# One product per query chunk with a mask 128 to 512 wide, and all head pairs written out

## The chip, the cores and the metric

The kernel runs on one core of a Trainium2 chip. The metric is device time in microseconds (us) of one execution. Engines are named as in the profile: PE is TensorE's matrix multiply and PEld its weight load, DVE is VectorE, ACT is ScalarE, POOL is GpSimd, and SP is SyncE, which issues most of the DMA transfers. PSUM is the memory of eight banks into which PE writes; one bank holds 512 numbers in each of 128 partitions.

## The reference, cut to what matters

One transformer layer: a layer norm, attention over 2 batches of 2048 tokens with 16 heads of 16 columns, a second layer norm and residual, then a mixture of experts. Only attention's scores matter here:

```python
scores = jnp.einsum('bhqd,bhkd->bhqk', qh, k_rec) / math.sqrt(d)
t = jnp.arange(s, dtype=jnp.float32)
decay = jnp.exp(-LAMBDA_DECAY * jnp.abs(t[:, None] - t[None, :]))
scores = scores * decay[None, None, :, :]
attn = jax.nn.softmax(scores, axis=-1)
out = jnp.einsum('bhqk,bhkd->bhqd', attn, v_rec)
```

The decay depends on the distance of query and key. For queries after the key it is a factor of the query times a factor of the key, and for queries before the key it is the inverse pair of factors. So it can be multiplied into queries and keys before the product, in two variants that the kernel calls FALL (right where the query comes after the key) and RISE (right where it comes before).

## The kernel before, in words

The program has three parts: a prologue (`prologue`: first norm, projections for the first heads), attention (`attention`), and the rest of the layer (`layer`: output projection, router, experts). The change lies in attention, with one load in the prologue. A second attention for large scores stands behind a branch and does not run here.

Attention takes 32 heads (2 batches of 16) one after the other. A head has 16 key tiles of 128 keys; a key tile meets 2048 queries, which are 4 chunks of 512. Scores of one key tile come in two halves of 1024 queries, that is two PSUM banks each. Three such halves have room (banks 0 to 5, `half_of`), so PE may write a half only when ACT has read the half three places before it: `scores` (L740) waits for `exp_done`. The other two banks hold the sums of the values, one per head in turn.

What each engine does in a head, in the order of its own program:
- PE: `scores` (L752) writes a half, and `products` (L764) adds the tile of two places earlier, probabilities times values, into the sums. Chunks of even and odd number use different rows of the array, so two score products stand side by side. The order is scores of the first half, products, scores of the second half, next tile. Once per head PE transposes the sums of the head before (L771).
- DVE: `mask` (L638) multiplies the 128 columns in which queries and keys are the same tokens, where FALL is right for one side only, by a mask, in place in PSUM. `read_far` (L646) takes one chunk of eight of the tiles ("far" tiles, numbers 0 to 3 and 12 to 15), so far away that a short series serves for its exponential; POOL finishes it (L604, L607). Once per head DVE copies the sums (L670) and divides (L675, L680).
- ACT: the exponential of each half (L841), 1024 wide, or 512 where DVE has the other chunk. The half that holds the tile's own tokens waits for `masked`.

Tiles are taken in the order 4, 0, 5, 1, 6, 2, 7, 3, 8, 12, 9, 13, 10, 14, 11, 15 (`MIXED`). The half with the tile's own tokens comes second in a far tile and first in another (`own_at`). So the halves repeat every two tiles; they are called here A (own half of a far tile), B (own half of the next tile), N (that tile's other half) and F (first half of the next far tile). PE's row is A, B, products, N, F, products, and eight such cycles make a head.

Within the own chunk the tile's keys stand at place `kt % 4` of four. `score_pieces` cuts the chunk there: RISE for queries before the tile, FALL from the tile on. A tile at place 0 has four products of 512 columns; at places 1 to 3 it has five, two of them 128 and 384 or 256 and 256 wide. A head has 16 x 4 + 12 = 76 score products.

`pairs` (L530) runs heads in pairs: the first pair, then a hardware loop of three turns with three pairs each (heads 2 to 19), then six pairs written out. The even head of each of the first twelve pairs also prepares later heads ("preparation"): two projections on PE and L657 to L666 on DVE.

Of the kernel before, what the change touches and what calls it, by code (L numbers as in the profile page):

```python
# [10 lines left out]
ALU = mybir.AluOpType  # L11
# [4 lines left out]
P = 128  # L16
# [4 lines left out]
DECAY = 0.01  # L21
# [89 lines left out]
def diagonal_masks(small):  # L111

    return carve(small, 1840, P), carve(small, 1968, P)


def chunk_at(c):
# [63 lines left out]
def prologue(nc, io, sem, ident, xT, V_all, decay, small, w_qk, w_unit, K_st, Q_st, work, ps, halves_dram, **_):  # L180
# [39 lines left out]
    with nc.Block() as block:  # L220
        @block.sync
        def _(sp):
            sp.dma_start(ident[:, :], io["c_ident"]).then_inc(ident_in, 16)
            for dst, name in ((w_k, "L0_attn_W_k"), (w_v, "L0_attn_W_v"), (w_dn, "L0_attn_W_down_kv"), (w_q, "L0_attn_W_q")):
                sp.dma_start(dst, rows(io[name])).then_inc(w_in, 16)
            sp.dma_start(w_uk[0:LAT], io["L0_attn_W_up_k"]).then_inc(w_in, 16)
            sp.dma_start(w_uv[0:LAT], io["L0_attn_W_up_v"]).then_inc(w_in, 16)
            def load_block(n):
                if n >= 4:
                    sp.wait_ge(xn_ready, n - 3)  # L230
                sp.dma_start(xin[n % 4], x_dram[n]).then_inc(x_in[n % 4], 16)

            for n in range(4):
                load_block(n)
            for r in range(P // STRIP):
                for sign in range(2):
                    sp.dma_start(decay[STRIP * r:STRIP * (r + 1), sign, :], io["c_decay"][sign]).then_inc(dec_in, 16)
            for mask, dst in enumerate(diagonal_masks(small)):
                sp.dma_start(dst, io["c_diag"][mask]).then_inc(dec_in, 16)
            for n in range(4, NB):  # L240
                load_block(n)
            for k in range(2 * QC):
                sp.wait_ge(prep_sb, k + 1)
                c, which = divmod(k, 2)
                store_halves(sp, halves_dram, part, slice(0, P), c, which, parts_out[which])

                if k in (2, 5, 6):
                    load_first_queries(sp, Q_st, halves_dram, max(0, k - 4), stack_in)
                elif k in (3, 4):
                    load_first_keys(sp, K_st, halves_dram, 0, k - 3, stack_in)  # L250
            sp.wait_ge(parts_out[0], 2 * 16 * QC)
            load_first_queries(sp, Q_st, halves_dram, QC - 1, stack_in)
            sp.wait_ge(parts_out[1], 2 * 16 * QC)
            sp.wait_ge(w_in, 6 * 16)
            sp.wait_ge(dec_in, 10 * 16)
            sp.wait_ge(stack_in, 16 * (4 * QC + 8))

        @block.gpsimd
# [28 lines left out]
        def _(dve):  # L287
# [22 lines left out]
            for n in range(NB):  # L310
                dve.wait_ge(x_in[n % 4], 16 * (n // 4 + 1))
                for j in range(CT):
                    i = nc.vector.bn_stats(bn[:, n, j], xin[n % 4][:, j])
                i.then_inc(stats, 1)
                dve.wait_ge(stats, n + 1)
                for j in range(CT):
                    i = nc.vector.bn_aggr(mv[:, n, j], bn[:, n, j])
                i.then_inc(aggr, 1)
                dve.wait_ge(aggr, n + 1)
                nc.vector.tensor_scalar(neg_mean[:, n], mv[:, n, :, 0], -1.0, None, ALU.mult)  # L320
                nc.vector.tensor_scalar(ve[:, n], mv[:, n, :, 1], LN_EPS, None, ALU.add).then_inc(var_eps, 1)
                if n == 1:
                    dve.wait_ge(eff_ps, 1)
                    nc.vector.tensor_copy(w_qk[:, 1], ps[:, 2, :].rearrange("p (k n) -> p k n", k=KD))
                    nc.vector.tensor_copy(w_veff, ps[:, 3, :].rearrange("p (k n) -> p k n", k=KD)).then_inc(eff_sb, 1)
                if n >= 3:
                    if n == 3:
                        dve.wait_ge(dec_in, 10 * 16)
                    prepare(n - 3)
            for k in range(NB - 3, 2 * QC):  # L330
                prepare(k)
# [100 lines left out]
def attention(nc, sem, ident, xT, V_all, decay, small, w_qk, w_unit, K_st, Q_st, work, ps, attn_dram, halves_dram, first_block, late_keys, **_):  # L432
# [4 lines left out]
    att = carve(work, 11776, KT, 2 * HD)  # L437
    split = carve(work, 12288, 2, CH)
    part = carve(work, 13312, 2, 2, 2, CH)
    dmask, _ = diagonal_masks(small)  # L440
    rden = carve(small, 256, CT, QC)
    bound = carve(small, 928, 2)
    bound_new = carve(small, 930, 2)
# [6 lines left out]
    names = ("vg w proj_ps proj_free prep_link prep_sb sc_ps masked exp_done pv_done o_sb oT_ps rden_sb att_sb far_read far_sq far_sb").split()  # L450
    s_ = {n: sem("a_" + n) for n in names}
    s_.update(att_out=sem("a_att_out"), stk0=sem("a_stk0"), stk1=sem("a_stk1"), out0=sem("a_out0"), out1=sem("a_out1"))
    bd_all, bd_link, flag, far_link = sem("a_bd_all"), sem("a_bd_link"), sem("a_flag"), sem("a_far_link")
    wait = lambda eng, name, v: eng.wait_ge(s_[name], v + PRIME)
    prime = lambda eng, *ns: [eng.sem_inc(s_[n], PRIME) for n in ns]

# [6 lines left out]
    PREPS = 2 * (NPAIR - PPU)  # L463
    chunk = lambda c: slice(c * CH, (c + 1) * CH)

    def cut(lo, hi):

        while lo < hi:
            end = min(hi, (lo // CH + 1) * CH)
            yield lo, end  # L470
            lo = end

    def score_pieces(kt, half):

        a, z = half * HALF, (half + 1) * HALF
        own = kt * P
        for lo, hi in cut(a, min(z, own)):
            yield lo, hi - lo, RISE
        for lo, hi in cut(max(a, own), z):
            yield lo, hi - lo, FALL  # L480

    RING = 3
    NFAR = 2 * (KT // 4)
# [20 lines left out]
    def own_at(kt):  # L504

        return 0 if first_half(kt) == kt * P // HALF else 1

    def half_of(turn, s, k):

        return 2 * ((turn * NHALF + 2 * s + k) % (ACC // 2))  # L510
# [10 lines left out]

        return n * NSTEP + s - 2

    def own_block(turn, s, kt):

        at = kt * P % HALF
        bank = half_of(turn, s, own_at(kt)) + at // CH
        return ps[:, bank, at % CH:at % CH + P]

    def pairs(eng, pair):  # L530

        pair(0, True, True, False, 0)
        with eng.Fori(1, 1 + 3 * RING, RING) as it:
            for j in range(RING):
                pair(it + j, True, False, False, (1 + j) % RING)
        for it in range(1 + 3 * RING, NPAIR - 1):
            pair(it, it < NPAIR - PPU, False, False, it % RING)
        pair(NPAIR - 1, False, False, True, (NPAIR - 1) % RING)

    with nc.Block() as block:  # L540
        @block.sync
# [42 lines left out]
        def _(pool):  # L584
# [11 lines left out]
            def far_probs(turn, n, s, order):  # L596

                kt = order[s]
                if kt not in FAR_CHUNK:
                    return  # L600
                done = n * NFAR + far_before(order, s) + 1
                p = probs[:, probs_of(turn, s), chunk(FAR_CHUNK[kt])]
                wait(pool, "far_read", done)
                nc.gpsimd.tensor_tensor(p, p, p, ALU.mult).then_inc(s_["far_sq"], 1)  # L604
                wait(pool, "far_sq", done)
                pool.sem_inc(far_link, 1)
                nc.gpsimd.tensor_scalar(p, p, 0.5, 0.5, ALU.mult, ALU.add).then_inc(s_["far_sb"], 1)  # L607

            def pair(it, prep, first, last, third):
# [21 lines left out]
        def _(dve):  # L631
# [3 lines left out]
            def mask(turn, n, s, kt):  # L635

                wait(dve, "sc_ps", n * NHALF + 2 * s + own_at(kt) + 1)
                nc.vector.tensor_tensor(own_block(turn, s, kt), own_block(turn, s, kt), dmask, ALU.mult).then_inc(s_["masked"], 1)  # L638

            def read_far(first, turn, n, s, kt):  # L640

# [78 lines left out]
        def _(pe):  # L720
# [19 lines left out]
            def scores(first, turn, n, s, k, order, far):  # L740
                par = turn % 2
                kt = order[s]
                half = half_at(kt, k)
                if not (first and halves_done(n, s, k) <= 0):
                    wait(pe, "exp_done", halves_done(n, s, k))
                if far or 2 * s + k < 3:
                    far_read(first, n, s, k, order)
                for q0, w, a in score_pieces(kt, half):
                    c = q0 // CH
                    tile = slice(c % 2 * TILE_ROWS, (c % 2 + 1) * TILE_ROWS)  # L750
                    at = c // 2 * CH + q0 % CH
                    m = nc.tensor.matmul(ps[:, half_of(turn, s, k) + c % 2, q0 % CH:q0 % CH + w],  # L752
                                         K_st[tile, par, a, kt * P:(kt + 1) * P], Q_st[tile, par, a, at:at + w], start=True, stop=True)
                m.then_inc(s_["sc_ps"], 1)

            def products(turn, n, s, order, far):
# [1792 lines left out]
def constants():  # L2549
# [2 lines left out]
    decay = np.exp(np.array([-DECAY, DECAY])[:, None, None] * np.broadcast_to(t, (STRIP, S)))  # L2552
    s, q = np.arange(P)[:, None], np.arange(P)[None, :]
    diag = np.where(s > q, np.exp(-2 * DECAY * (s - q)), 1.0)
    pack = lambda v: np.ascontiguousarray(v, dtype=np.float32).view(np.uint32)[:, ::2] >> 16 | np.ascontiguousarray(v, dtype=np.float32).view(np.uint32)[:, 1::2]
    above = s < q
    e = np.arange(NE)
    line = np.concatenate([e, e * S, e * P, np.arange(NT), (e[None, :] <= e[:, None]).reshape(-1)])
    route = np.concatenate([pack(above).view(np.float32), pack(np.ones((P, P))).view(np.float32), np.tile(line, (P, 1)).astype(np.float32)], axis=1)
    out = {"c_ident": np.eye(P), "c_decay": decay, "c_diag": np.stack([diag, diag.T]), "c_route": route, "c_zero": np.zeros((P, D))}  # L2560
    return {k: np.ascontiguousarray(v, dtype=np.float32) for k, v in out.items()}


# [15 lines left out]
```

## Time and profile before

| | |
|---|---|
| median of 3 runs (lowest, highest) | 1452.78 us (1446.84, 1455.47) |
| profiled execution: time, span in the trace | 1457.08 us, 1453.1 us |
| mean granted PE clock, as a share of 2.4 GHz | 0.956 |
| busy: PE, ACT, DVE, POOL | 1307.9, 1059.6, 711.9, 624.5 us |
| busy: score products L752, value products L764 | 422.8, 551.4 us |
| busy: exponentials L841, masks L638 | 866.0, 150.6 us |
| all DMA | 212.00 MB |

Attention stands between about 82 and 1081 us of the span. A group's busy time counts overlapping instructions once, so count times mean can be more than busy. PE's records of a product in full float32 come in twos. "Idle before" is the time in which an engine did nothing ahead of such an instruction, with what ended it.

### The profile page before, as it was taken

The numbers are of one execution on the slowest core, as the hardware profiler recorded it, in microseconds if no ns is written. First come the engines' busy times: TensorE is split into PE (matmuls) and PEld (weight loads), VectorE is DVE, ScalarE is ACT, GpSimd is POOL, SyncE is SP. The second block draws the span as 40 slices with busy tenths as digits, with TensorE's granted clock in tenths as the row PEclk, the third lists the DMA queues.
The fourth block names the chain that finished last, engine by engine and source line by source line (L and its number), as shares of the span: only waits on it lengthen the run. The fifth ranks groups of instructions, "written<-read, shape, count | busy, mean of one in ns | idle before, by whom it ended". The sixth has DMA issues, their size and how long they took to land. (4 is left out here: it accounts for less than half of the span.)

```text
span 1453.1 us, 27412 instructions
## 1 busy us (share of the span) xinstructions
PE 1307.9 (90%) x8496; PEld 582.6 (40%) x8497; DVE 711.9 (49%) x1948; ACT 1059.6 (73%) x1419; POOL 624.5 (43%) x745
## 2 busy tenths in 40 slices
PE   7879999999999999999999999999987867889881
PEld 4623333333333333333333333333335546657541
DVE  5525535454453535445354443333324566685754
ACT  4558898987989888898988899999953534544532
POOL 2525444443445444444444444444202543333574
PEclk9979999999999999999999999999988987999996
DMA  7775566654566655556665566546962224457843
GB/s 195 252 179 132 136 153 159 128 146 109 134 152 147 158 119 145 124 124 160 143 161 103 145 126 134 105 97 135 244 127 73 91 91 153 160 189 225 248 126 106
DMA packets 141170, 212.00 MB, mean 146 GB/s; under 512 B 56864, under 2 KB 102816, under 8 KB 132768
## 3 DMA queue, kind: packets, MB, share of 16 engines
q1 hardware_dynamic: 134496, 192.86, 53.6%
q0 software_dynamic: 6144, 16.79, 3.6%
q8 instruction: 77, 1.26, 0.4%
q14 instruction: 69, 0.57, 0.1%
q10 hardware_dynamic: 384, 0.52, 0.1%
HBM read 147.19 MB, written 67.11 MB: 147 GB/s over the span
## 5 line engine op out<-in xcount | busy, mean ns | idle before, releaser
L841 ACT ACTIVATE work<-ps 128x1024 f32<-128x1024 f32 (+1 forms) x1024 | 866.0, 928 | 139.4 <-DVE ps L638 109.2
L764 PE MATMUL ps<-work 128*32 128x512 f32 x4096 | 551.4, 611 | 4.3 <-POOL work L607 3.6
L752 PE MATMUL ps<-Q_st,K_st 64*128 64x512 f32 (+3 forms) x2432 | 422.8, 423 | 33.6 <-ACT work L841 14.3
L604 POOL TENSOR_TENSOR work<-work 128x512 f32<-128x512 f32 x248 | 257.9, 1040 | 413.5 <-DVE work L646 413.5
L752 PEld LDWEIGHTS ps<-Q_st,K_st 64*128 64x128 f32 x2432 | 225.0, 185 | 515.8 <-ACT work L841 259.9
L646 DVE TENSOR_SCALAR work<-ps 128x512 f32<-128x512 f32 x248 | 171.2, 690 | 286.5 <-PE ps L752 286.1
L638 DVE TENSOR_TENSOR ps<-ps,small 128x128 f32<-128x128 f32 x512 | 150.6, 298 | 261.7 <-PE ps L752 254.9
L607 POOL TENSOR_SCALAR work<-work 128x512 f32<-128x512 f32 x248 | 154.3, 622 | 49.1 <-POOL work L604 49.1
L764 PEld LDWEIGHTS ps<-work 128*32 128x32 f32 x4096 | 82.1, 108 | 128.5 <-issue 73.5
L2219 POOL DMA_INDIRECT xT<-y_dram,decay x64 | 65.5, 1023 | 62.8 <-DMA xT<-y_dram,decay 27.7
L2201 POOL DMA_INDIRECT xs_dram<-part,decay x64 | 66.5, 1039 | 56.2 <-DMA xs_dram<-part,decay 24.7
L2378 PE MATMUL ps<-stack,work 128*128 x384 | 55.1, 291 | 0.0
L2378 PEld LDWEIGHTS ps<-stack,work 128*128 128x128 f32 x384 | 50.5, 205 | 0.9 <-issue 0.9
L726 PE MATMUL ps<-xT,w_unit 128*128 (+1 forms) x96 | 47.6, 619 | 0.0
L2348 PE MATMUL ps<-decay,work 128*128 128x256 f32 x128 | 34.6, 425 | 11.9 <-DVE work L2427 11.9
L2434 DVE COPY work<-ps 128x512 f32<-128x512 f32 x48 | 33.1, 689 | 23.3 <-PE ps L2360 22.7
L2360 PE MATMUL ps<-ident,work 128*128 128x128 f32 x192 | 32.3, 294 | 12.4 <-DVE work L2434 10.9
L2285 ACT ACTIVATE work<-work,small 128x256 f32<-128x256 f32 x32 | 16.9, 590 | 34.4 <-POOL small L2227 34.3
L2396 PE MATMUL ps<-stack,work 64*128 x96 | 36.5, 463 | 5.1 <-ACT work L2277 4.2
L589 POOL COPY work<-V_all 128x256 f32 (+1 forms) x32 | 12.6, 397 | 63.2 <-PE ps L764 62.4
L2263 ACT ACTIVATE decay<-ps 128x128 f32<-128x128 f32 x48 | 13.2, 276 | 36.2 <-PE ps L2378 36.1
L2272 ACT COPY small<-stack 64x256 f32 x48 | 19.3, 402 | 27.7 <-PE ps L2397 27.3
(184 smaller groups left out, 1149.9 us busy)
## 6 DMA issues: line engine op xcount, KB each, us to landing
K_st<-halves_dram SPq DMA_DIRECT2D x248, 256.0 KB, 5.5
halves_dram<-work SPq DMA_DIRECT2D x64, 512.0 KB, 3.9
Q_st<-halves_dram SPq DMA_DIRECT2D x248, 128.0 KB, 5.8
work<-xs_dram SPq DMA_DIRECT2D x96, 128.0 KB, 2.6
y_dram<-work SPq DMA_DIRECT2D x48, 256.0 KB, 2.8
work<-in_L_attn_x SPq DMA_DIRECT2D x16, 512.0 KB, 7.3
attn_dram<-work SPq DMA_DIRECT2D x16, 256.0 KB, 6.9
work<-attn_dram SPq DMA_DIRECT2D x8, 512.0 KB, 4.5
```

The lines of the kernel that those rows point to most:

```text
L604: nc.gpsimd.tensor_tensor(p, p, p, ALU.mult).then_inc(s_["far_sq"], 1)
L607: nc.gpsimd.tensor_scalar(p, p, 0.5, 0.5, ALU.mult, ALU.add).then_inc(s_["far_sb"], 1)
L638: nc.vector.tensor_tensor(own_block(turn, s, kt), own_block(turn, s, kt), dmask, ALU.mult).then_inc(s_["masked"], 1)
L646: nc.vector.tensor_scalar(probs[:, probs_of(turn, s), chunk(c)], ps[:, half_of(turn, s, 0) + c % 2], SCALE, 1.0, ALU.mult, ALU.add).then_i ...
L726: m = nc.tensor.matmul(ps[:, bank], w_unit[:, which, k], xT[:, k, at:at + CH] if isinstance(at, int) else xT[:, k, bass.ds(at, CH)], start ...
L752: m = nc.tensor.matmul(ps[:, half_of(turn, s, k) + c % 2, q0 % CH:q0 % CH + w], K_st[tile, par, a, kt * P:(kt + 1) * P], Q_st[tile, par, a ...
L764: m = nc.tensor.matmul(ps[STRIP * c:STRIP * (c + 1), ACC + par], Vg[:, par, kt], probs[:, probs_of(turn, s), chunk(c)], start=s == 0, stop ...
L841: nc.scalar.activation(probs[:, probs_of(turn, s), chunks[0] * CH:(chunks[-1] + 1) * CH], src, ACT.Exp, scale=SCALE).then_inc(s_["exp_done ...
L2201: nc.gpsimd.indirect_dma_start(xs_dram[r // 4], bass.IndirectOffsetOnAxis(ap=at, axis=0), xn[r % 2][:, j], None).then_inc(put_done[r % 2][ ...
L2219: nc.gpsimd.indirect_dma_start(yg[n % 2][:, j, i], None, y_dram[b], bass.IndirectOffsetOnAxis(ap=at, axis=0)).then_inc(fetched(n, j, i), 16)
L2378: m = nc.tensor.matmul(ps[:, GU[g % 2], at:at + P], xsT[:, g % 2, k, a], w_gu[:, k * NE * P:(k + 1) * NE * P][:, bass.ds(experts[i][a], P) ...
L2396: nc.tensor.matmul(ps[:, DOWN[0], 0:D], hT[0:MR, g % 2], w_dr[0:MR, bass.ds(experts[i][0] * 2, D)], start=True, stop=True)
```

## The change

Four edits: every score product is 512 wide, and the own chunk is taken with FALL as a whole; the mask covers the own chunk from its first column to the end of the tile's own tokens, so 128, 256, 384 or 512 columns for places 0 to 3, from one constant of 128 x 512 that replaces the two of 128 x 128; the loop over pairs is written out in Python, so all 16 pairs stand in the program; POOL's extra semaphore step between its two far instructions goes.

```diff
+def wide_mask(small):
+
+    return carve(small, 400, CH)
...
-            for mask, dst in enumerate(diagonal_masks(small)):
-                sp.dma_start(dst, io["c_diag"][mask]).then_inc(dec_in, 16)
+            sp.dma_start(wide_mask(small), io["c_wide"]).then_inc(dec_in, 16)
...
-    def score_pieces(kt, half):
-
-        a, z = half * HALF, (half + 1) * HALF
-        own = kt * P
-        for lo, hi in cut(a, min(z, own)):
-            yield lo, hi - lo, RISE
-        for lo, hi in cut(max(a, own), z):
-            yield lo, hi - lo, FALL
+    def decay_of(kt, c):
+
+        return FALL if c >= kt // CT else RISE
...
+    def own_chunk(turn, s, kt):
+
+        width = (kt % CT + 1) * P
+        return ps[:, half_of(turn, s, own_at(kt)) + kt // CT % 2, 0:width], wide[:, CH - width:]
 
     def pairs(eng, pair):
 
-        pair(0, True, True, False, 0)
-        with eng.Fori(1, 1 + 3 * RING, RING) as it:
-            for j in range(RING):
-                pair(it + j, True, False, False, (1 + j) % RING)
-        for it in range(1 + 3 * RING, NPAIR - 1):
-            pair(it, it < NPAIR - PPU, False, False, it % RING)
-        pair(NPAIR - 1, False, False, True, (NPAIR - 1) % RING)
+        for it in range(NPAIR):
+            pair(it, it < NPAIR - PPU, it == 0, it == NPAIR - 1, it % RING)
...
-                pool.sem_inc(far_link, 1)
...
-                nc.vector.tensor_tensor(own_block(turn, s, kt), own_block(turn, s, kt), dmask, ALU.mult).then_inc(s_["masked"], 1)
+                own, mended = own_chunk(turn, s, kt)
+                nc.vector.tensor_tensor(own, own, mended, ALU.mult).then_inc(s_["masked"], 1)
...
-                for q0, w, a in score_pieces(kt, half):
-                    c = q0 // CH
+                for c in (2 * half, 2 * half + 1):
+                    a = decay_of(kt, c)
...
+    before = np.arange(P - CH, P)[None, :]
+    wide = np.where(s > before, np.exp(-2 * DECAY * (s - before)), 1.0)
```

PE's program in the first head of the mixed order, from the scores of tile 1's own half to those of tile 2's own half (L752 are scores, L764 value products, L771 the transposes), before:

```order
L752 MATMUL ps<-Q_st,K_st 128x128
L752 MATMUL ps<-Q_st,K_st 128x384
L752 MATMUL ps<-Q_st,K_st 128x512 x2
L752 MATMUL ps<-Q_st,K_st 128x256 x2
L764 MATMUL ps<-work 32x512 x4
L752 MATMUL ps<-Q_st,K_st 128x512 x2
L771 MATMUL ps<-ident,work 128x128 x4
L752 MATMUL ps<-Q_st,K_st 128x512 x2
L764 MATMUL ps<-work 32x512 x4
L752 MATMUL ps<-Q_st,K_st 128x256 x2
```

The same place after (scores are now L737, value products L749, transposes L756):

```order
L737 MATMUL ps<-Q_st,K_st 128x512 x4
L749 MATMUL ps<-work 32x512 x4
L737 MATMUL ps<-Q_st,K_st 128x512 x2
L756 MATMUL ps<-ident,work 128x128 x4
L737 MATMUL ps<-Q_st,K_st 128x512 x2
L749 MATMUL ps<-work 32x512 x4
```

Six score products in front of the first value products became four, and nothing changed its place.

DVE's program there, from tile 0's far chunk to the mask of tile 7, before (L646 reads the far chunk, L638 masks, L670 copies the sums, L675 and L680 divide them):

```order
L646 TENSOR_SCALAR work<-ps 128x512
L638 TENSOR_TENSOR ps<-ps,small 128x128 x2
L670 COPY work<-ps 128x512
L646 TENSOR_SCALAR work<-ps 128x512
L638 TENSOR_TENSOR ps<-ps,small 128x128 x2
L646 TENSOR_SCALAR work<-ps 128x512
L638 TENSOR_TENSOR ps<-ps,small 128x128
L675 RECIPROCAL small<-ps 128x16
L680 TENSOR_TENSOR work<-ps,small 128x4x4x16
L638 TENSOR_TENSOR ps<-ps,small 128x128
```

After (masks are L624, the far chunk L632, the copy L656, the division L661 and L666):

```order
L632 TENSOR_SCALAR work<-ps 128x512
L624 TENSOR_TENSOR ps<-ps,small 128x128
L624 TENSOR_TENSOR ps<-ps,small 128x256
L656 COPY work<-ps 128x512
L632 TENSOR_SCALAR work<-ps 128x512
L624 TENSOR_TENSOR ps<-ps,small 128x256
L624 TENSOR_TENSOR ps<-ps,small 128x384
L632 TENSOR_SCALAR work<-ps 128x512
L624 TENSOR_TENSOR ps<-ps,small 128x384
L661 RECIPROCAL small<-ps 128x16
L666 TENSOR_TENSOR work<-ps,small 128x4x4x16
L624 TENSOR_TENSOR ps<-ps,small 128x512
```

The instructions stand in the same order; the masks have their new widths.

## Rows read from the trace of the kernel before

**Rows 1.** Busy time by stretch: two heads with preparation, one head without; columns named.
```profile
core 0: us, PE busy (x) PEld busy (x) DVE busy (x) ACT busy (x) POOL busy (x), PEclk, DMA share, GB/s
717.50:779.50 62.00, 60.95 (x428) 21.25 (x424) 29.98 (x68) 54.18 (x65) 28.01 (x36) 1.00 0.60 142
900.40:928.80 28.40, 28.38 (x213) 9.99 (x209) 11.34 (x27) 26.77 (x33) 13.63 (x18) 1.00 0.60 123
```

**Rows 2.** TensorE in time order, one head; start us, us, engine, line, operation.
```profile
896.87 0.85 PE L752 MATMUL ps<-Q_st,K_st 64*128 64x512 f32 x5
...
899.40 1.07 PE L764 MATMUL ps<-work 128*32 128x512 f32 x8
900.40 0.78 PE L752 MATMUL ps<-Q_st,K_st 64*128 64x128 f32 x6
...
903.12 0.50 PE L752 MATMUL ps<-Q_st,K_st 64*128 64x512 f32 x2
903.55 1.07 PE L764 MATMUL ps<-work 128*32 128x512 f32 x8
904.54 0.73 PE L752 MATMUL ps<-Q_st,K_st 64*128 64x256 f32 x6
...
907.93 0.91 PE L752 MATMUL ps<-Q_st,K_st 64*128 64x384 f32 x5
908.76 1.06 PE L764 MATMUL ps<-work 128*32 128x512 f32 x8
909.76 0.74 PE L752 MATMUL ps<-Q_st,K_st 64*128 64x512 f32 x4
910.43 1.07 PE L764 MATMUL ps<-work 128*32 128x512 f32 x8
```

**Rows 3.** All engines in time order, the same head's first cycle.
```profile
897.41 0.65 DVE L638 TENSOR_TENSOR ps<-ps,small 128x128 f32<-128x128 f32 x2 [0.73 <-PE ps L752]
...
898.63 0.62 POOL L607 TENSOR_SCALAR work<-work 128x512 f32<-128x512 f32 x1 [0.20 <-POOL work L604]
...
900.99 0.54 DVE L638 TENSOR_TENSOR ps<-ps,small 128x128 f32<-128x128 f32 x2 [0.88 <-PE ps L752]
...
901.33 1.02 ACT L841 ACTIVATE work<-ps 128x1024 f32<-128x1024 f32 x1 [0.24 <-DVE ps L638]
```

**Rows 4.** All engines in time order, a wait of TensorE for ScalarE.
```profile
797.36 2.43 ACT L841 ACTIVATE work<-ps 128x1024 f32<-128x1024 f32 x3 [0.70 <-DVE ps L638]
...
798.43 0.55 PE L752 MATMUL ps<-Q_st,K_st 64*128 64x512 f32 x3 [0.22 <-ACT work L841]
```

**Rows 5.** Groups of instructions, shapes apart; count, busy us, mean ns, idle before.
```profile
L841 ACT ACTIVATE work<-ps 128x1024 f32<-128x1024 f32 x776 | 747.2, 1028 | 124.6 <-DVE ps L638 109.2 <-PE ps L752 2.3
...
L638 DVE TENSOR_TENSOR ps<-ps,small 128x128 f32<-128x128 f32 x512 | 150.6, 298 | 261.7 <-PE ps L752 254.9
...
L657 DVE TENSOR_TENSOR work<-ps,decay 128x512 f32<-128x512 f32 x24 | 16.5, 689 | 1.1
...
L680 DVE TENSOR_TENSOR work<-ps,small 128x256 f32<-128x256 f32 x32 | 13.6, 425 | 2.0
```

**Rows 6.** VectorE's copy, once per head, in three stretches; duration, first and last start.
```profile
L670 DVE COPY work<-ps x19: 680/681/682, 150.6 to 717.6; 128x512 f32<-128x512 f32 x19
...
L670 DVE COPY work<-ps x5: 681/681/682, 717.6 to 841.2; 128x512 f32<-128x512 f32 x5
...
L670 DVE COPY work<-ps x7: 681/681/681, 841.2 to 1011.6; 128x512 f32<-128x512 f32 x7
```

**Rows 7.** TensorE, then ScalarE, at the loop's first jump back.
```profile
335.30 0.50 PE L752 MATMUL ps<-Q_st,K_st 64*128 64x512 f32 x2 [2.70 <-issue]
...
336.17 1.02 ACT L841 ACTIVATE work<-ps 128x1024 f32<-128x1024 f32 x1 [2.17 <-DVE ps L638]
```

**Rows 8.** The page's transfers by line: KB each, us to landing.
```profile
work<-in_L_attn_x SPq DMA_DIRECT2D x16, 512.0 KB, 7.3
```

More of the change, by code:

```diff
@@ L254, in _ @@
             sp.wait_ge(w_in, 6 * 16)
-            sp.wait_ge(dec_in, 10 * 16)
+            sp.wait_ge(dec_in, 9 * 16)
             sp.wait_ge(stack_in, 16 * (4 * QC + 8))
@@ L327, in _ @@
                     if n == 3:
-                        dve.wait_ge(dec_in, 10 * 16)
+                        dve.wait_ge(dec_in, 9 * 16)
                     prepare(n - 3)
@@ L439, in attention @@
     part = carve(work, 13312, 2, 2, 2, CH)
-    dmask, _ = diagonal_masks(small)
+    wide = wide_mask(small)
     rden = carve(small, 256, CT, QC)
@@ L452, in attention @@
     s_.update(att_out=sem("a_att_out"), stk0=sem("a_stk0"), stk1=sem("a_stk1"), out0=sem("a_out0"), out1=sem("a_out1"))
-    bd_all, bd_link, flag, far_link = sem("a_bd_all"), sem("a_bd_link"), sem("a_flag"), sem("a_far_link")
+    bd_all, bd_link, flag = sem("a_bd_all"), sem("a_bd_link"), sem("a_flag")
     wait = lambda eng, name, v: eng.wait_ge(s_[name], v + PRIME)
@@ L464, in attention @@
     chunk = lambda c: slice(c * CH, (c + 1) * CH)
[L466 to L471, printed above, removed]
-    def score_pieces(kt, half):
-        a, z = half * HALF, (half + 1) * HALF
-        own = kt * P
-        for lo, hi in cut(a, min(z, own)):
-            yield lo, hi - lo, RISE
-        for lo, hi in cut(max(a, own), z):
-            yield lo, hi - lo, FALL
+    def decay_of(kt, c):
+        return FALL if c >= kt // CT else RISE
     RING = 3
@@ L522, in tiles_done @@
         return n * NSTEP + s - 2
[L524 to L528, printed above, removed]
+    def own_chunk(turn, s, kt):
+        width = (kt % CT + 1) * P
+        return ps[:, half_of(turn, s, own_at(kt)) + kt // CT % 2, 0:width], wide[:, CH - width:]
     def pairs(eng, pair):
-        pair(0, True, True, False, 0)
-        with eng.Fori(1, 1 + 3 * RING, RING) as it:
-            for j in range(RING):
-                pair(it + j, True, False, False, (1 + j) % RING)
-        for it in range(1 + 3 * RING, NPAIR - 1):
-            pair(it, it < NPAIR - PPU, False, False, it % RING)
-        pair(NPAIR - 1, False, False, True, (NPAIR - 1) % RING)
+        for it in range(NPAIR):
+            pair(it, it < NPAIR - PPU, it == 0, it == NPAIR - 1, it % RING)
     with nc.Block() as block:
@@ L747, in scores @@
                     far_read(first, n, s, k, order)
-                for q0, w, a in score_pieces(kt, half):
-                    c = q0 // CH
+                for c in (2 * half, 2 * half + 1):
+                    a = decay_of(kt, c)
                     tile = slice(c % 2 * TILE_ROWS, (c % 2 + 1) * TILE_ROWS)
-                    at = c // 2 * CH + q0 % CH
-                    m = nc.tensor.matmul(ps[:, half_of(turn, s, k) + c % 2, q0 % CH:q0 % CH + w],
-                                         K_st[tile, par, a, kt * P:(kt + 1) * P], Q_st[tile, par, a, at:at + w], start=True, stop=True)
+                    m = nc.tensor.matmul(ps[:, half_of(turn, s, k) + c % 2], K_st[tile, par, a, kt * P:(kt + 1) * P],
+                                         Q_st[tile, par, a, half * CH:(half + 1) * CH], start=True, stop=True)
                 m.then_inc(s_["sc_ps"], 1)
@@ L2559, in constants @@
     route = np.concatenate([pack(above).view(np.float32), pack(np.ones((P, P))).view(np.float32), np.tile(line, (P, 1)).astype(np.float32)], axis=1)
-    out = {"c_ident": np.eye(P), "c_decay": decay, "c_diag": np.stack([diag, diag.T]), "c_route": route, "c_zero": np.zeros((P, D))}
+    out = {"c_ident": np.eye(P), "c_decay": decay, "c_diag": np.stack([diag, diag.T]), "c_wide": wide, "c_route": route, "c_zero": np.zeros((P, D))}
     return {k: np.ascontiguousarray(v, dtype=np.float32) for k, v in out.items()}
```

## The prediction

> **What bounds the kernel now.** I read the busy times by stretch first. Without preparation a head takes 28.40 us, and in it PE has work for 28.38 and ACT for 26.77 [rows 1]. So two engines are nearly full at once, and a third, DVE, at 11.34 us, stands in the path between them: whatever lengthens DVE's step may lengthen the head though DVE is idle more than half of the time.
>
> Then PE's row in time order, to see what a cycle (A, B, products, N, F, products) consists of. An uncut pair of halves takes 0.67 us from its start to the products behind it (909.76 to 910.43), and the products take 1.00 (908.76 to 909.76) [rows 2]. So PE's floor for a cycle is 2 x (0.67 + 1.00) = 3.34 us. A cut pair takes up to 0.83 (907.93 to 908.76) [rows 2]; the 0.16 between them are what PE pays for the additional pieces there.
>
> Third, the path from engine to engine around one A. A's scores start at 896.87, its mask at 897.41: 0.54 [rows 2, 3]. The mask takes 0.30 [rows 5]. In the next cycle the mask starts at 900.99 and the exponential at 901.33, 0.34 later, so 0.04 lie between the mask's end and ACT [rows 3]. The exponential takes 1.02 [rows 3]. F needs the place that A held: with three halves of room it comes three places later. Where PE really waited for ACT, it started at 798.43 after an exponential from 797.36 on, 1.07, that is 0.05 after its end [rows 4]. A half alone takes 0.43 until the products start (903.12 to 903.55) [rows 2], and these 1.00, and then the next A starts. The loop is closed: 0.54 + m + 0.04 + 1.02 + 0.05 + 0.43 + 1.00 = 3.08 + m, where m is the mask of A. With m = 0.30 it is 3.38, as good as PE's floor of 3.34. The kernel is balanced on both, and ACT's idle time says the same from its side: 109.2 of its 124.6 us before wide exponentials end with a mask [rows 5].
>
> **The change part by part.**
>
> *Fewer products.* 12 of 76 score products of a head go. PE's floor for a head is seven cycles of 3.34 and the one with the transposes, 4.10 (below): 27.5 us, where it takes 28.4. At most 0.9 us a head are to be had, if nothing else is late next. Matmul busy time, which I used for "full", is called a bad measure of how near TensorE is to its limit by the Trainium skill ("Perfetto Trace Analysis", section "Identifying the Most-Contended Engine"); it asks for the busy share of the weight loads instead, which is 9.99 of 28.40 us here, 35% [rows 1]. By that rule PE has room and taking products away gives nothing; by the rows a cut pair is up to 0.16 us longer than an uncut one with no gap behind it. The trace disagrees, and I go by the rows; by the rule the first rival below would have no chance at all.
>
> *Wider masks.* A mask of 128 columns takes 298 ns. The nearest rows for more are the division, 256 columns from PSUM, 425 ns, and the projection's scaling, 512 columns from PSUM, 689 ns [rows 5]. Both write to the work space and not to PSUM, so they bound by likeness only; below, a mask could stay at 0.30 whatever its width, and above, it could be as dear per column as the first 128 (1.19 for 512). The ends are far apart: with 0.30 throughout a head by the loop below would be 27.9 us and the kernel near 1427, with 1.19 it would be 31.2 and the kernel near 1531. I take the line through the three rows, which are of the same engine and read the same memory: 0.30, 0.43, 0.56, 0.69. A place-3 tile's mask is then 0.39 longer, the mean over four places 0.20, a head's 16 masks 3.1.
>
> What of it lies on the path is the loop above. A's tiles in a head are 0, 1, 2, 3, 12, 13, 14, 15, so m takes each width twice, and a cycle becomes 3.38, 3.51, 3.64 or 3.77, all over PE's floor of 3.34: the loop sets the pace, no longer PE. Two cycles have their own limit. In the first of a head the products at 899.40 start 0.15 after POOL's far chunk ends (898.63 + 0.62) [rows 2, 3]; POOL is held up there by work for the next head, and I leave that cycle at its 3.53 (896.87 to 900.40). In the second, 4.14 long (900.40 to 904.54), the transposes stand before F, which starts at 903.12, 2.72 after A [rows 2]; the loop asks for 0.54 + 0.43 + 0.04 + 1.02 + 0.05 = 2.08 there, so the wider mask is hidden and 4.14 falls to 4.10 by the uncut pair. The head: 3.53 + 4.10 + 3.64 + 3.77 + 3.38 + 3.51 + 3.64 + 3.77 = 29.34 us. Against 28.40 that is +0.94, from a change that gives PE less to do. The mask of B costs nothing: it is done while ACT is still at A's exponential (1.02).
>
> Behind a mask DVE's queue holds the far chunk's reading, the copy and the division. In a head without preparation DVE has 17 us of room, so these are not late. In a head with preparation the second half is DVE's to pace, and growth there may come through whole or be lost in waits for the projections; I carry the same 0.94 for those 12 heads, between -0.9 (PE's saving alone) and +3.1 (all of DVE's growth). Heads 0 and 31, with another order or without far chunks, I take alike. 32 x 0.94 = +30 us.
>
> *Pairs written out.* The copy that each head has once gives the pace of three stages [rows 6]: in the loop 18 heads take 717.6 - 150.6 = 567.0 us, 63.0 a pair; the next two pairs, the same work written out, 123.6, 61.8 a pair. The loop jumps back twice, and at the first of them PE stands still for 2.70 us with no semaphore to wait for and ACT for 2.17 [rows 7]. Written out, nine pairs at 61.8 save 10.8 us. The heads from 717.6 on run without such stops, so I expect straight code to be fetched in time in the rest as well; if it isn't, this saving goes to nothing.
>
> *The rest.* One constant of 256 KB in place of two of 64 KB goes ahead of the input blocks 4 to 7 on SP's queue. A block of 512 KB lands in 7.3 us [rows 8], so 128 KB more are up to 1.8 us by its rate; the blocks before it and their norms cover that, and I count zero. POOL's step of a semaphore goes between two instructions on an engine with half its time free: zero.
>
> **Sum.** Profiled execution 1457.1 + 30 - 10.8 = 1476. That execution was 4.3 above the median of the runs, 1452.8, which gives 1472. My loop adds up waits that need not all meet, and it leaves out overlaps of 0.02 to 0.05 us between one engine's instructions; that would take up to 0.05 from a cycle, 2 us or more from attention as a whole. I say 1471.
>
> **Rivals.**
> - *PE keeps the pace, the masks are hidden* (faster). Place: the wait of ACT for A's mask. It would need the loop to be shorter than PE's 3.34, so m under 0.26 on average; masks that hardly grow with width, or an exponential of A that starts late only because PE is late, would do it. For it: PE is at 28.38 of 28.40. Against it: even the narrowest mask makes 3.38. Price: -0.9 x 32 - 10.8 = -40, 1413. If half of the growth is hidden, the two mask terms cancel and only the loop's 10.8 remains: 1442.
> - *The loop over engines is right and part of it hidden in heads with preparation* (no change). There PE and DVE wait for each other already; if these 12 heads stay as they are, 20 x 0.94 - 10.8 = +8, 1461; if the other heads are milder as well, about 1455.
> - *Writing out brings nothing* (slower still): fetches of code cost elsewhere what the jumps cost now. +30: 1483.
> - *DVE's queue decides in heads with preparation* (slower still): all 3.1 us of growth in 12 heads, 12 x 2.2 = 26 more: 1497.
>
> **How the numbers follow.** A change of under 0.5%, 7.3 us, can't be told from none here: 1445.5 to 1460. Forecast 0.66, with its own range from 1463 to 1480; first rival 0.08; hidden in part 0.13, half of it under 1460; no gain by writing out 0.07; DVE's queue 0.06. From 1458 to 1483 about 0.8 are held. Faster 0.07, the same 0.09, slower 0.84.
>
> **What would show it.** Right: heads without preparation take 29.1 to 29.5 us, PE has gaps in front of F that end with ACT's exponential, ACT waits longer for masks than 109 us in all, masks of 512 columns take about 0.69 us, cycles lengthen with the place of A's tile, uncut pairs take 0.67 everywhere, and no stop of over 2 us is left between heads. Wrong: heads of 27.5 us with PE full (the masks are hidden), or masks that take much more or less than the line, or new stops of PE that end with nothing.

## The result and the profile after

The changed kernel takes 1469.41 us (median of 4 runs, 1466.26 to 1470.41), the kernel before 1454.12 in the same comparison: 1.0107 times as long, 95% interval 1.0063 to 1.0151. That is +15.3 us, with an interval from +9 to +22. 1471 was predicted, from 1452.8.

The heads, by the copy that DVE makes once per head (columns as in [rows 6]; L656 is L670 of before), in the same three stages:

```profile
L656 DVE COPY work<-ps x19: 678/680/682, 154.9 to 727.6; 128x512 f32<-128x512 f32 x19
...
L656 DVE COPY work<-ps x5: 678/680/681, 727.6 to 854.9; 128x512 f32<-128x512 f32 x5
...
L656 DVE COPY work<-ps x7: 680/680/681, 854.9 to 1031.8; 128x512 f32<-128x512 f32 x7
```

A head without preparation takes (1031.8 - 854.9) / 6 = 29.48 us, against 28.40. A pair with preparation takes 63.65 in the second stage, against 61.8, and the same 63.6 in the first, where 63.0 stood with the loop: the stops at its ends are gone. From the first of these copies to the last, 28 heads, it is 876.9 against 861.0, +15.9.

Busy time in two heads with preparation and in one without, as [rows 1]:

```profile
727.60:791.20 63.60, 61.95 (x404) 18.50 (x400) 35.33 (x67) 54.04 (x65) 27.77 (x36) 1.00 0.59 137
913.50:943.00 29.50, 29.21 (x200) 8.77 (x203) 14.21 (x28) 26.90 (x33) 13.67 (x18) 1.00 0.57 118
```

In a head without preparation PE has 200 instructions in place of 213 and is shown busy for 29.21 us, longer than before: its records overlap, and waits hide in the overlap (shown with e3 and in the account of the prediction below). Its granted clock is 2.4 GHz throughout, so no time went there.

The groups that answer to [rows 5] (L826 the exponentials, L624 the masks):

```profile
L826 ACT ACTIVATE work<-ps 128x1024 f32<-128x1024 f32 x776 | 748.6, 1026 | 140.7 <-DVE ps L624 133.1 <-PE ps L749 1.6
...
L624 DVE TENSOR_TENSOR ps<-ps,small 128x512 f32<-128x512 f32 x128 | 88.9, 694 | 42.4 <-PE ps L737 42.4
L624 DVE TENSOR_TENSOR ps<-ps,small 128x384 f32<-128x384 f32 x128 | 72.0, 563 | 71.7 <-PE ps L737 71.7
L624 DVE TENSOR_TENSOR ps<-ps,small 128x256 f32<-128x256 f32 x128 | 55.2, 431 | 51.3 <-PE ps L737 47.1
L624 DVE TENSOR_TENSOR ps<-ps,small 128x128 f32<-128x128 f32 x128 | 38.1, 298 | 76.0 <-PE ps L737 75.6
```

The masks take 0.298, 0.431, 0.563 and 0.694 us, where 0.30, 0.43, 0.56 and 0.69 stood in the prediction. ACT waits for them 133.1 us instead of 109.2.

PE's row in one head (columns as in [rows 2]; L737 scores, L749 value products):

```profile
912.56 0.90 PE L737 MATMUL ps<-Q_st,K_st 64*128 64x512 f32 x4
...
916.06 0.79 PE L737 MATMUL ps<-Q_st,K_st 64*128 64x512 f32 x4
...
920.22 0.73 PE L737 MATMUL ps<-Q_st,K_st 64*128 64x512 f32 x4
...
921.88 1.05 PE L737 MATMUL ps<-Q_st,K_st 64*128 64x512 f32 x4
922.86 1.07 PE L749 MATMUL ps<-work 128*32 128x512 f32 x8
923.86 0.49 PE L737 MATMUL ps<-Q_st,K_st 64*128 64x512 f32 x2
924.57 0.50 PE L737 MATMUL ps<-Q_st,K_st 64*128 64x512 f32 x2 [0.22 <-ACT work L826]
...
927.67 0.87 PE L737 MATMUL ps<-Q_st,K_st 64*128 64x512 f32 x4
...
931.12 0.82 PE L737 MATMUL ps<-Q_st,K_st 64*128 64x512 f32 x4
...
934.63 0.92 PE L737 MATMUL ps<-Q_st,K_st 64*128 64x512 f32 x4
...
938.27 1.00 PE L737 MATMUL ps<-Q_st,K_st 64*128 64x512 f32 x4
...
942.03 0.91 PE L737 MATMUL ps<-Q_st,K_st 64*128 64x512 f32 x4
```

The rows at 912.56, 916.06, 920.22, 923.86, 927.67, 931.12, 934.63, 938.27 and 942.03 are starts of A. The eight cycles take 3.50, 4.16, 3.64, 3.81, 3.45, 3.51, 3.64 and 3.76; predicted were 3.53, 4.10, 3.64, 3.77, 3.38, 3.51, 3.64 and 3.77. In the group from 921.88 the products start only 0.98 later, where an uncut pair of before took 0.67: there F waits for the exponential of an A with a mask of 384. In the next one B waits (924.57).

### The profile page after: what moved, and what is told of

Same layout as the page of the kernel before. It is cut to its first block and busy times, and to the rows that moved or that the text cites. A ratio compares the mean times of both kernels' runs of the same rounds, so it can differ in the third digit from the quotient of the medians.

```text
span 1464.3 us, 23834 instructions
## 1 busy us (share of the span) xinstructions
PE 1313.0 (90%) x8112; PEld 531.3 (36%) x8113; DVE 798.4 (55%) x1948; ACT 1061.6 (72%) x1419; POOL 626.5 (43%) x745
## 5 line engine op out<-in xcount | busy, mean ns | idle before, releaser
L826 ACT ACTIVATE work<-ps 128x1024 f32<-128x1024 f32 (+1 forms) x1024 | 868.0, 926 | 156.0 <-DVE ps L624 133.1
L749 PE MATMUL ps<-work 128*32 128x512 f32 x4096 | 548.3, 608 | 1.1 <-POOL work L592 1.1
L737 PE MATMUL ps<-Q_st,K_st 64*128 64x512 f32 x2048 | 443.4, 478 | 39.5 <-ACT work L826 22.3
L737 PEld LDWEIGHTS ps<-Q_st,K_st 64*128 64x128 f32 x2048 | 182.4, 184 | 560.1 <-ACT work L826 315.5
L624 DVE TENSOR_TENSOR ps<-ps,small 128x256 f32<-128x256 f32 (+3 forms) x512 | 245.6, 496 | 241.4 <-PE ps L737 236.9
L632 DVE TENSOR_SCALAR work<-ps 128x512 f32<-128x512 f32 x248 | 171.0, 690 | 241.1 <-PE ps L737 241.1
L749 PEld LDWEIGHTS ps<-work 128*32 128x32 f32 x4096 | 81.3, 108 | 144.7 <-issue 89.5
L712 PE MATMUL ps<-xT,w_unit 128*128 128x512 f32 x96 | 47.6, 618 | 0.0
L575 POOL COPY work<-V_all 128x256 f32<-128x256 f32 x32 | 12.7, 398 | 63.6 <-PE ps L749 62.8
L2445 DVE SCALAR_TENSOR_TENSOR work<-xT,decay,work 128x256 f32<-128x256 f32 x64 | 26.9, 479 | 18.9 <-issue 14.6
```

The lines of the kernel that those rows point to most:

```text
L624: nc.vector.tensor_tensor(own, own, mended, ALU.mult).then_inc(s_["masked"], 1)
L632: nc.vector.tensor_scalar(probs[:, probs_of(turn, s), chunk(c)], ps[:, half_of(turn, s, 0) + c % 2], SCALE, 1.0, ALU.mult, ALU.add).then_i ...
L712: m = nc.tensor.matmul(ps[:, bank], w_unit[:, which, k], xT[:, k, at:at + CH] if isinstance(at, int) else xT[:, k, bass.ds(at, CH)], start ...
L737: m = nc.tensor.matmul(ps[:, half_of(turn, s, k) + c % 2], K_st[tile, par, a, kt * P:(kt + 1) * P], Q_st[tile, par, a, half * CH:(half + 1 ...
L749: m = nc.tensor.matmul(ps[STRIP * c:STRIP * (c + 1), ACC + par], Vg[:, par, kt], probs[:, probs_of(turn, s), chunk(c)], start=s == 0, stop ...
L826: nc.scalar.activation(probs[:, probs_of(turn, s), chunks[0] * CH:(chunks[-1] + 1) * CH], src, ACT.Exp, scale=SCALE).then_inc(s_["exp_done ...
```

## The experiments

Each is a kernel with its own profile, timed beside the kernel before; ratios are to the kernel before and carry their 95% interval. Lines that begin with `...` in the edits stand for code left out. Theory: the loop of engines through A's mask sets a head's pace, and writing out the pairs saves the jumps. Rivals: PE's products set it; the sum of DVE's work sets it, wherever it lies.

**The two halves of the change apart.** e1 puts the written-out pairs into the kernel before; e2 puts the loop back into the changed one.

```diff
 e1: kernel before
-        pair(0, True, True, False, 0)
-        with eng.Fori(1, 1 + 3 * RING, RING) as it:
...
+        for it in range(NPAIR):
+            pair(it, it < NPAIR - PPU, it == 0, it == NPAIR - 1, it % RING)
 e2: changed kernel, the reverse
```

> The kernel before with all 16 pairs written out and nothing else changed. Theory (loop of engines through A's mask, plus a saving by writing out): the stops at the two jumps go, heads without preparation in the middle take 28.7 as in the written-out heads 21 and 23 of before, a pair with preparation 61.8, attention is 10 to 12 us shorter, the kernel about 0.75% faster (near 1443). Rival (straight code is fetched late): PE stops of more than 1 us turn up in other places and the time is within 3 us of before.

> The changed kernel with the loop over pairs put back (and the semaphore step on GpSimd). Theory: both stops of about 4.4 us a turn return, and 0.2 us a pair; about 1481, 1.8% over before. Rival: if writing out saved nothing, 1470 as the changed kernel.

e1: 1440.48 us, ratio 0.9919 (0.9891 to 0.9947). e2: 1486.0, 1.0224 (1.0175 to 1.0272). The copies of e1 in two stages, then of e2 in the loop, and PE at e2's first jump back:

```profile
L665 DVE COPY work<-ps x19: 681/682/682, 151.2 to 707.4; 128x512 f32<-128x512 f32 x19
...
L665 DVE COPY work<-ps x7: 680/682/683, 830.9 to 1001.3; 128x512 f32<-128x512 f32 x7
```

```profile
L662 DVE COPY work<-ps x19: 680/681/683, 152.8 to 738.0; 128x512 f32<-128x512 f32 x19
```

```profile
343.23 0.50 PE L743 MATMUL ps<-Q_st,K_st 64*128 64x512 f32 x2 [3.23 <-issue]
```

The 18 heads take 567.0 with the loop and 556.2 without it in the kernel before (-10.8), 585.2 and 572.7 in the changed one (-12.5). PE's stop at the jump is there again, 3.23 us. e2 is 5 us over the 1481 expected, which lies within its interval. No stop of PE over 1.5 us is left between the heads of e1 and of the changed kernel. Theory held. With the loop or without it, products and masks together cost 18.2 or 16.5 us in these 18 heads, 0.9 to 1.0 a head.

**Products and masks apart.** e3 has whole products and masks over the own 128 columns; the rest of the own chunk stays unmended, and places 2 and 3 take RISE (an edit to `decay_of`, not shown, which e5, e6, e7 and e9 have too). e4 has cut products and wide masks. In the code, `ps[:, ...` stands for the choice of bank.

```diff
 e3: changed kernel, own_chunk
-        return ps[:, ..., 0:width], wide[:, CH - width:]
+        lo, hi = width - P, width
+        return ps[:, ..., lo:hi], wide[:, CH - width + lo:CH - width + hi]
 e4: changed kernel, scores by score_pieces as before; the mask holds 1 over the columns before the tile
```

> The changed kernel with whole products, but the mask covers only the tile's own 128 columns; the rest of the own chunk stays unmended (places 2 and 3 take the RISE factors so that numbers stay small). Theory: with m = 0.30 everywhere a head without preparation falls from 29.5 to between 27.9 and 28.3 us, a pair with preparation from 63.6 to about 61.4, the kernel to 1435 to 1443. Rival (the loss comes from the whole products, for instance from later scores of the own half): heads stay at 29 us or more.

> The changed kernel with the products cut as before and the mask as wide as after (ones over the columns before the tile). Theory: the loop through A's mask keeps its length and PE's cut pairs add to it where A itself is cut: 29.5 to 29.9 us a head without preparation, 64.1 a pair with preparation, the kernel 4 to 10 us over the changed one. Rival (PE sets the pace and the masks only add waits beside it): a head takes 28.4 plus what masks add, 30.4 or more, 0.9 over the changed kernel's head.

e3: 1431.06, 0.9856 (0.9818 to 0.9893). e4: 1474.1, 1.0155 (1.0111 to 1.0199). Copies in the first and third stage of e3, then in the third of e4:

```profile
L658 DVE COPY work<-ps x19: 680/681/682, 151.0 to 704.3; 128x512 f32<-128x512 f32 x19
...
L658 DVE COPY work<-ps x7: 680/681/682, 827.3 to 997.4; 128x512 f32<-128x512 f32 x7
```

```profile
L668 DVE COPY work<-ps x7: 680/682/682, 857.9 to 1035.8; 128x512 f32<-128x512 f32 x7
```

28.35 and 29.65 us a head without preparation. The wide masks alone cost 1.25 (e4 against e1's 28.40), and with them whole products save only 0.17 (29.65 and 29.48), so the loss is the masks'. With narrow masks whole products gain 0.05 (28.35 against 28.40); that is just over the 27.9 to 28.3 expected, and well over the formula's 27.9. A pair with preparation takes 61.48 against e1's 61.80, near the 61.4 expected. So PE's additional pieces were almost hidden. As a whole e3 is faster than expected, and 9 us faster than e1 (1431.06 and 1440.48); the 28 heads from the first of these copies to the last have 3.7 of them (846.4 and 850.1), and where the rest comes from is open.

**Where the mask lies.** e5 has wide masks in A alone, e6 in B alone; the other ones cover 128 columns and leave the rest unmended.

```diff
 e5
+        lo, hi = 0 if kt in FAR_CHUNK else width - P, width
 e6
+        lo, hi = width - P if kt in FAR_CHUNK else 0, width
```

> The changed kernel with wide masks in A alone (the own half of far tiles); B's masks cover the own 128 columns only, the rest of B's own chunk stays unmended (places 2 and 3 with the RISE factors). Theory (the loop runs through A's mask): heads without preparation stay near 29.3 us, although half of DVE's growth is gone; a pair with preparation 63.1. Rival (the sum of DVE's work decides, wherever it lies): half of the growth gives half of the loss, 28.8 us.

> The reverse: wide masks in B alone, A's masks over the own 128 columns, the rest of A's own chunk unmended. Theory: B's mask is done while ACT is still at A, so a head without preparation falls to 28.2 to 28.5 us, near that with narrow masks throughout; a pair with preparation 62.2. Rival (sum of DVE's work): 28.8 us, the same as with A alone.

e5: 1463.56, 1.0058 (1.0033 to 1.0083). e6: 1446.18, 0.9951 (0.9926 to 0.9976). First and third stage of e5, then of e6:

```profile
L658 DVE COPY work<-ps x19: 680/680/681, 154.2 to 722.3; 128x512 f32<-128x512 f32 x19
...
L658 DVE COPY work<-ps x7: 680/680/681, 848.5 to 1025.5; 128x512 f32<-128x512 f32 x7
```

```profile
L658 DVE COPY work<-ps x19: 681/681/682, 151.9 to 712.6; 128x512 f32<-128x512 f32 x19
...
L658 DVE COPY work<-ps x7: 681/682/682, 837.2 to 1009.1; 128x512 f32<-128x512 f32 x7
```

29.50 and 28.65 us. In heads without preparation A's masks bring the whole loss of 1.1 over e3, with half of DVE's additional work; B's bring 0.3 alone and nothing beside A's. B's 0.3 is a little more than expected. In pairs with preparation B's masks count as well: e5 takes 63.12 a pair and e6 62.30, where e3 takes 61.48 and the changed kernel 63.63. So there A's masks bring 1.64, B's 0.82 and both together 2.15. In neither kind of head is the sum of DVE's work the cause, since the two equal halves of it cost different amounts.

**The limit below.** e7 masks 64 columns, e9 none (ACT waits for the scores); both leave the rest unmended.

```diff
 e7
+        lo, hi = width - P, width - P // 2
 e9
-                        mask(2 * third + par, n, s, kt)
-                            if k == own_at(kt):
-                                wait(act, "masked", n * NSTEP + s + 1)
-                            else:
-                                wait(act, "sc_ps", n * NHALF + 2 * s + k + 1)
+                            wait(act, "sc_ps", n * NHALF + 2 * s + k + 1)
```

> Whole products and a mask over 64 of the own 128 columns, the rest unmended (places 2 and 3 with the RISE factors). m is about 0.23, so the loop is 3.31 and PE's floor 3.34. Theory: the pace changes hands here, a head without preparation takes 27.5 to 27.9 us, 0.3 to 0.5 less than with 128 columns, and PE's gaps that end with ACT all but go. Rival (something else than the mask's length has taken over at 128 columns already): as with 128 columns within 0.1.

> Whole products and no mask at all: VectorE's 512 masks are left out, ScalarE waits for the scores alone (places 2 and 3 with the RISE factors so that numbers stay small). Theory: with the mask and its hand-over gone the loop is about 2.7 us and PE's floor of 27.5 us a head without preparation is reached at last, 27.4 to 27.7, with no gap of PE that ends with ScalarE. Rival (the 28.1 us seen with half masks are PE's own, and the floor of 27.5 was reckoned too low): 28.0 to 28.1 again.

e7: 1432.79, 0.9846 (0.9798 to 0.9893). e9: 1400.1, 0.9627 (0.9581 to 0.9674). Third stage of e7, then of e9:

```profile
L658 DVE COPY work<-ps x7: 680/681/681, 821.9 to 990.5; 128x512 f32<-128x512 f32 x7
```

```profile
L658 DVE COPY work<-ps x7: 691/692/692, 797.7 to 962.2; 128x512 f32<-128x512 f32 x7
```

28.10 and 27.42 us. e7 missed its range of 27.5 to 27.9: the pace did not change hands at m = 0.23. (e7's time can't be told from e3's; its heads can.) With no mask the head meets PE's floor of 27.5, which had been added up from the rows of before. A rival is ACT, which is as good as full there too, as the busy time of one head of e9 shows (columns as in [rows 1]):

```profile
870.00:897.40 27.40, 27.37 (x198) 8.00 (x200) 6.82 (x11) 26.57 (x33) 13.60 (x18) 1.00 0.54 116
```

ACT is busy for 26.57 of 27.40 us. But in heads 25 to 27 F's scores start 0.19 us or more after the end of the exponential that they need, where a wait for ACT ends 0.05 after it [rows 4], and a pair whose B does wait takes no longer than one without a wait, 0.66 both. So PE sets e9's pace, with ACT close behind, and the floor was right; at 64 columns the mask's path still sets the pace. What the sum of the loop lacked is seen in e3, where products are whole and masks narrow:

```profile
892.34 0.79 PE L739 MATMUL ps<-Q_st,K_st 64*128 64x512 f32 x4
...
893.07 1.06 PE L751 MATMUL ps<-work 128*32 128x512 f32 x8
...
894.06 0.91 PE L739 MATMUL ps<-Q_st,K_st 64*128 64x512 f32 x4
894.46 0.19 PEld L739 LDWEIGHTS ps<-Q_st,K_st 64*128 64x128 f32 x2 [0.22 <-ACT work L828]
...
894.90 1.07 PE L751 MATMUL ps<-work 128*32 128x512 f32 x8
```

The pair A, B from 894.06 takes 0.84 until the products, as long as a cut pair of before, with nothing cut: B's weight load waits for ACT. B needs the place of N, whose exponential ACT takes after those of A and B, and these start late with A's mask. So a late mask reaches PE by F and, behind two more exponentials, by B.

**Two versions with the right result.** e8 has pairs written out and products whole only where 128 columns mend them. e10 has all products whole, with the shorter of two masks: 128, 256, 256, 128.

```diff
 e8: e1, in score_pieces; mask transposed at the last place
+        if kt % CT == CT - 1:
+            own += P
 e10: changed kernel
+        return FALL if c > own or c == own and kt % CT < CT // 2 else RISE
...
+        if at < CT // 2:
+            return ps[:, bank, 0:(at + 1) * P], wide[:, CH // 2 - (at + 1) * P:CH // 2]
+        return ps[:, bank, at * P:CH], wide[:, CH // 2:CH // 2 + (CT - at) * P]
```

> The kernel before with all pairs written out and the products left whole where 128 columns mend them: at place 0 with FALL as before, at place 3 with RISE for the whole own chunk and the transposed mask; places 1 and 2 stay cut. All masks 128 wide, 8 additional products a head in place of 12. Theory: heads without preparation 28.2 to 28.3 us, pairs with preparation 61.5; 3 to 5 us less than the kernel before with pairs written out, so 1437 to 1441. Rival (PE no longer matters once the loop stands at 3.38): the same as pairs written out alone.

> Whole products with the cheaper of two masks: places 0 and 1 with FALL and a mask over the columns up to the own tile's end, places 2 and 3 with RISE and a mask over the columns from the own tile on, so 128, 256, 256 and 128 wide, and nothing left unmended. Theory: A's masks make cycles of 3.38 and 3.51; a head without preparation 28.5 to 28.8 us, between the narrow masks' 28.35 and the changed kernel's 29.49, a pair with preparation about 62.0; near the kernel before with pairs written out, 1440 to 1446. Rival (the widest mask alone sets the pace of a head): no narrower than 29 us.

e8: 1441.39, 0.9897 (0.9865 to 0.993). e10: 1444.22, 0.9939 (0.9913 to 0.9964). Third stage of e8, then of e10:

```profile
L667 DVE COPY work<-ps x7: 681/681/681, 831.9 to 1002.2; 128x512 f32<-128x512 f32 x7
```

```profile
L659 DVE COPY work<-ps x7: 681/681/682, 835.5 to 1007.3; 128x512 f32<-128x512 f32 x7
```

e8 takes 28.38 us a head without preparation: the rival was right, taking away 4 of 12 pieces gains nothing over e1 that can be told. e10 takes 28.63, within the 28.5 to 28.8 that the loop gave. Neither can be told to be better than e1 (0.9919), which beats both the kernel before and the changed one by writing out the pairs and nothing else.

## Why the prediction was right, point by point

- *The loop through A's mask*: shown. Eight cycles came out within 0.08 us of the forecast, all but one within 0.06; e5 and e6 put the loss in A. +1.08 a head without preparation was measured where +0.94 stood; the rest is in cycles of A with B's wait (3.45 for 3.38, 4.16 for 4.10). One term of the sum was too small, the 0.43 from F to its products. Followed from instruction to instruction through heads 25 to 27, the other terms come out as they stand, to 0.06, wherever F waits. But where N's scores start less than 0.2 us ahead of F's, F's products follow 0.48 to 0.56 after F: in five of eight cycles of the kernel before, in three of e3, in two of the changed kernel. So the sum comes out short, by more with narrow masks (27.9 for 28.40 in the kernel before and 28.35 in e3) than with wide ones (29.34 for 29.48). The +0.94 is such a sum less a measured time; sum less sum would have been +1.4. That it came so near is in part luck.
- *Heads with preparation*: 63.65 a pair is 1.85 more than the written-out pair of before, 0.93 a head as carried. The mean over both kinds hits better than either reasoned for: that DVE's queue there neither hid nor added was not argued, and it came out so. e5 and e6 show that it is not A's loop alone in these heads (A's masks bring 1.64 a pair and B's 0.82 over e3), so the carried figure was right by luck; how B's masks reach the pace there was not followed.
- *Mask durations*: the line through three rows was right to 0.005 us.
- *Writing out*: -10.8 by e1, exactly the forecast, and no stop of PE over 1.5 us between heads: straight code was fetched in time.
- *"At most 0.9 us a head are to be had" from fewer products*: this step failed in its reading of the row, without harm to the sum. 0.05 is had with narrow masks (e3), nothing in e8. The 0.16 of a cut pair were not "what PE pays for the additional pieces": the pair of six pieces at 904.54 [rows 2] has its products 0.67 later, as an uncut pair, and in the pair from 907.93, which takes 0.83, B waits for ACT. In the kernel before:

```profile
905.21 1.07 PE L764 MATMUL ps<-work 128*32 128x512 f32 x8
```

```profile
907.25 1.03 ACT L841 ACTIVATE work<-ps 128x1024 f32<-128x1024 f32 x1
```

```profile
908.33 0.19 PEld L752 LDWEIGHTS ps<-Q_st,K_st 64*128 64x128 f32 x2
```

  The exponential of the N before ends at 908.28, and B's weight load starts 0.05 later, as in [rows 4]. In this head (heads 25 and 27 are the same) seven of eight F and six of eight B start so: the kernel before already ran at ACT's hand-back, not at PE's floor. Over heads 2 to 29, a pair in which B does not wait and which no projection follows takes 0.66 with a cut at places 2 and 3 and 0.71 with one at place 1, so only the cut into 128 and 384 of place 1 costs something, 0.05; e8 takes away cuts at place 3. I had set a rule of the Trainium skill ("Perfetto Trace Analysis", section "Identifying the Most-Contended Engine") aside, by which matmul busy time does not tell how near PE is to its limit, because PE's row had no gap and cut pairs were longer. The runs side with the rule: PE was shown busy for 28.38 of 28.40 us, and yet taking its pieces away gained 0.05 us or nothing (e3, e8); whole products reach 27.42 only once the masks are gone (e9). That section of the Trainium skill asks for two measures together, matmul work done against the peak and the weight loads' busy share; the prediction named only the second. Here the share alone does not tell the limit either: in e9, where PE sets the pace, it is 8.00 of 27.40, 29%, less than the 35% of the kernel before.
- *"The mask of B costs nothing"*: right beside A's wide masks in heads without preparation (29.50 in e5, 29.48 in the changed kernel), wrong alone (e6, +0.3) and in pairs with preparation (63.63 against e5's 63.12).
- *Signs that did not come*: an uncut pair takes 0.98 (921.88) where 0.67 was to stand everywhere, and PE's row of the head shown has no gap in front of F; F's waits are in the overlap of the records.
- *Outside the heads*: the profiled spans differ by 11.2 us only (1453.1 and 1464.3), less than the heads' 15.9. From the last copy to the end before took 367.1 and after 359.7, and the experiments, with the same code there, 357.7 (e1) to 364.6 (e2, e7). PE's mean granted clock in that stretch was 0.87 of 2.4 GHz before, 0.90 after and in e1, and 0.88 in e2 and e7: the longer the stretch, the lower the clock. I take that for the spread between executions, not for the change. For the 28 heads the forecast was 28 x 0.94 - 10.8 = 15.5, where 15.9 was measured; that the whole time was hit to 2 us is luck, given this spread.

## What to carry to other kernels

When two engines are both nearly full, add up the loop that runs through the buffer ring between them, hand-overs included, before asking what a cheaper instruction on either saves: here 0.54 + mask + 0.04 + 1.02 + 0.05 + 0.43 + 1.00 told the head with wide masks to 0.5% (and with narrow ones to 1.6%, 27.9 for 28.35), and DVE, idle half of the time, was in it. Work moved into such a loop costs most of its length: A's masks, 1.6 us a head longer in all, cost 1.15 in heads without preparation (e5 against e3). And the time freed on PE, which only looked full, was worth 0.05 there. Before an engine is called full, look for waits in its weight loads. A change that joins a gain and a loss should be run as two: the pairs written out alone are 0.8% faster (e1), the products and masks alone 2.2% slower (e2).

## What was not expected of the hardware

A pair of score halves shown without a gap can hold a wait: here 0.17 us (894.06 in e3) to 0.31 us (921.88 in the changed kernel), measured as what the pair takes over 0.67. The records overlap, and the wait stood in the weight loads' row alone ("0.22 <-ACT" at 894.46). And the cost of a jump back in the loop was larger with the changed body, 12.5 us against 10.8 for two jumps and nine pairs; why was not tried.
